# A state-space scan in a one-core network: B and C repeated by DMA, scan input in PSUM, convolution by diagonal tap matrices on TensorE

## What was changed

- The feed reads B from SBUF and writes one buffer in PSUM (three banks, 1104 columns); the scan reads its input there. The feed of a state is no longer issued ahead of the scan of the state before.
- The product of a state waits for the feed of the next state, not for its own scan alone.
- The whole projection of x (dt, B, C) is stored by ScalarE in float32, written to HBM, and B and C are read back repeated over 128 partitions, four states to a DMA. The selecting products on TensorE, the splitting on VectorE and the copies of C on ScalarE are gone.
- The convolution becomes four TensorE products for each channel group with diagonal matrices of the taps over a padded copy; GpSimd makes the matrices once a layer. The VectorE taps are gone.
- The skip is written back into PSUM, and the gate moves from GpSimd to VectorE.

```diff
     "project out": 14,
-    "square": 1, "root": 3, "affine": 6, "first tap": (7, 7, 9), "silus": 10,
-    "low rank": 10, "store mid": 13, "soften": 12,
-    "centre": 0, "eps": 2, "scale": 5, "convolve": (7, 8, 9), "split": 10, "finish": 14, "mixed": 15, "skip": 2,
-    "gate": 5,
+    "square": 1, "root": 3, "affine": 6, "store": (7, 7, 8, 10, 10, 10, 10, 10, 10),
+    "store x": 10, "soften": 12,
+    "centre": 0, "eps": 2, "scale": 5, "finish": 14, "mixed": 15, "skip": 1,
+    "taps": 5,
...
+        fed_in = psum[:, 3:6].rearrange("p b c -> p (b c)")[:, 0:DT3 * CT]
+        hs = sb("states", [128, 2, DT3 * CT])
...
+            def repeat_states(n, c, q):
+                if not is_first(n):
+                    sp.wait_ge(fed, DS * (n - 1) + QS * (q + 1))
+                    sp.wait_ge(produced, DS * (n - 1) + QS * (q + 1))
+                states = slice(QS * q, QS * (q + 1))
+                for tile, first, landed in ((bt, 0, b_landed[q]), (ct, DS, c_landed[q])):
+                    rows = bc_rows[c % 2, first + QS * q:first + QS * (q + 1)]
+                    sp.dma_start(tile[:, states], rows.unsqueeze(0).broadcast_to([128, QS, CT])).then_inc(landed, 16)
+
+            def chunk_loads(n, l, c):
+                sp.wait_ge(xd_stored, n + 1)
+                sp.dma_start(bc_rows[c % 2], xd[0:2 * DS]).then_inc(bc_written, 16)
+                sp.wait_ge(bc_written, 16 * n + 16)
...
             def project_in(n, l, m):
...
+                bank = banks[6 + m % 2][:, 0:CT]
+                if DT3 <= m < 2 * DT3:
+                    if m == DT3:
+                        pe.wait_ge(taps_ready, l + 1)
+                    d = m - DT3
+                    for k in range(DCONV):
+                        mm = pe.matmul(bank.rearrange("p (b t) -> p b t", t=T), taps[:, d, k], padded[:, d, :, k:k + T],
+                                       start=(k == 0), stop=(k == DCONV - 1))
...
+            def store_x(n):
                 act.wait_ge(x_summed, n + 1)
                 act.wait_ge(dt_summed, DT3 * n + 1)
-                act.activation(dtr[low, :], banks[6][low, 0:CT], ACT.Copy).then_inc(dtr_stored, 1)
...
+                act.activation(xd[:], banks[6][0:XD, 0:CT], ACT.Copy).then_inc(xd_stored, 1)
...
-            def add_skip(n, l, c):
+            def add_skip_and_gate(n, l, c):
                 dve.wait_ge(reduced, DS * (n + 1) + 1)
                 dve.wait_ge(out_landed, 16 * l + 16)
+                for d in range(DT3):
+                    dve.scalar_tensor_tensor(banks[d][:, 0:CT], xa[:, c % 2, d], skip[:, d:d + 1], banks[d][:, 0:CT],
+                                             ALU.mult, ALU.add).then_inc(skipped, 1)
                 dve.wait_ge(out_summed, n + 1)
+                dve.wait_ge(in_stored, Z * (n + 1))
                 for d in range(DT3):
-                    dve.scalar_tensor_tensor(yg[:, d], xa[:, c % 2, d], skip[:, d:d + 1], banks[d][:, 0:CT],
-                                             ALU.mult, ALU.add).then_inc(skipped, 1)
+                    dve.wait_ge(skipped, DT3 * n + d + 2)
+                    last = dve.tensor_tensor(yg[:, d], banks[d][:, 0:CT], zs[:, c % 2, d], ALU.mult)
+                last.then_inc(gated, 1)
...
             def feed(n, c, s):
                 i = DS * n + s
-                dve.wait_ge(b_spread, i + 1)
+                dve.wait_ge(b_landed[s // QS], 16 * n + 16)
                 if s == 0:
                     dve.wait_ge(dtx_ready, n + 1)
-                if not (is_first(n) and s < DEEP):
-                    dve.wait_ge(scanned, i - DEEP + 1)
-                dve.tensor_tensor(dbx[:, s % DEEP].rearrange("p (d t) -> p d t", d=DT3), dtx[:, c % 2],
-                                  banks[3 + s % 2][:, 0:CT].unsqueeze(1).broadcast_to([128, DT3, CT]), ALU.mult).then_inc(fed, 1)
+                if not (is_first(n) and s == 0):
+                    dve.wait_ge(scanned, i)
+                dve.tensor_tensor(fed_in.rearrange("p (d t) -> p d t", d=DT3), dtx[:, c % 2],
+                                  bt[:, s].unsqueeze(1).broadcast_to([128, DT3, CT]), ALU.mult).then_inc(fed, 1)
...
-                    dve.tensor_tensor_scan(hs[:, s % DEEP], da[:, s % DEEP].rearrange("p d b t -> p (d b t)"), dbx[:, s % DEEP], 0.0,
+                    dve.tensor_tensor_scan(hs[:, s % 2], da[:, s % DEEP].rearrange("p d b t -> p (d b t)"), fed_in, 0.0,
                                            ALU.mult, ALU.add).then_inc(scanned, 1)
...
             def states(n, l, c):
                 for s in range(DS):
                     i = DS * n + s
-                    pool.wait_ge(scanned, i + 1)
-                    pool.wait_ge(c_stored, i + 1)
+                    if is_last(n) and s == DS - 1:
+                        pool.wait_ge(scanned, i + 1)
+                    else:
+                        pool.wait_ge(fed, i + 2)
+                    pool.wait_ge(c_landed[s // QS], 16 * n + 16)
```

## The computation

```python
xz = einsum('bld,ed->ble', u, in_proj_w)          # u: normed stream, 64 sequences x 23 steps x 192
x, z = split(xz, 2, axis=-1)                      # 384 channels each
xp = pad(x, ((0, 0), (D_CONV - 1, 0), (0, 0)))
x = silu(sum(conv_w[:, k] * xp[:, k:k + L, :] for k in range(D_CONV)) + conv_b)
dt, Bm, Cm = split(einsum('bld,ed->ble', x, x_proj_w), [DT_RANK, DT_RANK + D_STATE], axis=-1)
dt = softplus(einsum('blr,dr->bld', dt, dt_proj_w) + dt_proj_b)
def step(h, xs):                                  # 16 states for each channel
    dA = exp(dt_t[:, :, None] * A)
    h = dA * h + (dt_t * x_t)[:, :, None] * B_t[:, None, :]
    return h, einsum('bds,bs->bd', h, C_t)
y = (scan(step) + x * D_skip) * silu(z)
out = einsum('bld,ed->ble', y, out_proj_w)
```

## Baseline

| | before |
|---|---|
| time, median of 3 | 2528.8 us (2526.3 to 2532.45) |
| profiled execution, its own time | 2531.89 us |
| profiled span | 2530.1 us |
| VectorE (DVE) busy, whole span | 1741.8 us (69%) |
| GpSimd (POOL) busy | 967.2 us (38%) |
| ScalarE (ACT) busy | 951.1 us (38%) |
| TensorE (PE) busy | 1793.7 us (71%) |
| scan, L1735, x256 | 812.0 us, mean 3172 ns |
| feed, L1721, x256 | 329.2 us, mean 1286 ns |
| product, L1772, x256 | 701.1 us, mean 2742 ns |
| DMA over 40 slices | between 0 and 216 GB/s |

### One profiled run, no edit

One profiled execution on the slowest core, in us unless ns is written; L12 is line 12 of the kernel. 1 busy time (PEld: TensorE's weight loads), 2 busy tenths in 40 slices (PEclk: granted clock), 3 DMA queues, 4 the chain that ended last, 5 costly groups with the idle time before them and its releaser, 6 DMA issues. The chain is left out here.

```text
span 2530.1 us, 23877 instructions
## 1 busy us (share of the span) xinstructions
PE 1793.7 (71%) x7388; PEld 1136.7 (45%) x7388; DVE 1741.8 (69%) x1739; ACT 951.1 (38%) x1953; POOL 967.2 (38%) x463
## 2 busy tenths in 40 slices
PE   7988882888367766766766766767667666673993
PEld 3566772455233433433433433333333333352993
DVE  3155532111469998998998998998998998932442
ACT  0132232111145445444544544544544535321331
POOL 3122213000414544544554554554554554813003
PEclk9898875889578888888988988988988978875997
DMA  9100001232200000000000000000000000033112
GB/s 216 59 1 0 0 0 44 71 90 60 65 0 1 1 0 12 0 0 5 2 0 11 0 0 7 1 0 11 1 0 5 1 0 0 0 75 126 37 41 68
DMA packets 34635, 64.08 MB, mean 25 GB/s; under 512 B 6988, under 2 KB 28512, under 8 KB 33304
## 3 DMA queue, kind: packets, MB, share of 16 engines
q1 hardware_dynamic: 27875, 50.93, 7.6%
q0 software_dynamic: 6656, 11.91, 1.6%
HBM read 45.59 MB, written 17.20 MB: 25 GB/s over the span
## 5 line engine op out<-in xcount | busy, mean ns | idle before, releaser
L1772 POOL TENSOR_TENSOR c_states<-states,c_repeated 128x1104 f32<-128x1104 f32 x256 | 701.1, 2742 | 760.0 <-DVE states L1735 740.9
L1735 DVE TENSOR_TENSOR_SCAN states<-decay,state_in 128x1104 f32<-128x1104 f32 x256 | 812.0, 3172 | 8.5 <-issue 8.5
L1502 PE MATMUL banks<-c_states,const_ident 128*128 128x368 f32 x1536 | 636.6, 559 | 158.2 <-DVE y L1704 83.2
L1502 PEld LDWEIGHTS banks<-c_states,const_ident 128*128 128x128 f32 x1536 | 335.5, 226 | 351.8 <-DVE y L1704 89.1
L1621 ACT ACTIVATE decay<-dt,a_neg 128x352 f32<-128x352 f32 x768 | 393.3, 576 | 106.8 <-DVE dt L1677 106.0
L1721 DVE TENSOR_TENSOR state_in<-dt_x,banks 128x1104 f32<-128x1104 f32 x256 | 329.2, 1286 | 16.1 <-PE banks L1490 13.0
L1627 ACT ACTIVATE c_repeated<-banks 128x368 f32<-128x368 f32 x256 | 119.9, 468 | 304.6 <-PE banks L1495 304.0
L1429 PE MATMUL banks<-ss_un,layer_in 96*128 96x368 f32 x384 | 152.6, 540 | 76.3 <-DVE conv_sum L1649 44.3
L967 DVE TENSOR_TENSOR moe_expert_hidden<-moe_gate_silu,banks 128x460 f32<-128x460 f32 x32 | 20.3, 633 | 202.9 <-ACT moe_gate_silu L949 202.9
L1429 PEld LDWEIGHTS banks<-ss_un,layer_in 96*128 96x128 f32 x384 | 77.8, 213 | 148.9 <-DVE conv_sum L1649 65.6
L1495 PE MATMUL banks<-bc_parts,const_spread 96*128 96x368 bf16 x256 | 91.1, 356 | 65.9 <-ACT c_repeated L1627 65.9
(11 more groups left out here) (248 smaller groups left out, 2498.0 us busy)
## 6 DMA issues: line engine op xcount, KB each, us to landing
signal<-in_x SPq DMA_DIRECT2D x4, 2109.4 KB, 16.4
moe_expert_in<-in_moe_in SPq DMA_DIRECT2D x8, 768.0 KB, 7.5
moe_all_in<-in_moe_in SPq DMA_DIRECT2D x1, 4608.0 KB, 24.3
moe_all_out<-in_moe_out SPq DMA_DIRECT2D x1, 4608.0 KB, 35.8
moe_expert_out<-in_moe_out SPq DMA_DIRECT2D x8, 384.0 KB, 9.1
slots<-zeros SPq DMA_DIRECT2D x1, 2880.0 KB
moe_slot_rows<-slots SPq DMA_DIRECT2D x30, 96.0 KB, 1.9
results<-moe_tile_results SPq DMA_DIRECT2D x30, 96.0 KB, 1.6
```

The costliest lines, as they stand in the source:

```text
L1502: mm = pe.matmul(banks[d][:, 0:CT], consts["ident"][:], prod[:, s % DEEP, d * CT:(d + 1) * CT], start=(s == 0), stop=(s == DS - 1))
L1735: dve.tensor_tensor_scan(hs[:, s % DEEP], da[:, s % DEEP].rearrange("p d b t -> p (d b t)"), dbx[:, s % DEEP], 0.0, ALU.mult, ALU.add).the ...
L1772: pool.tensor_tensor(prod[:, s % DEEP].rearrange("p (d t) -> p d t", d=DT3), hs[:, s % DEEP].rearrange("p (d t) -> p d t", d=DT3), cs[:, s ...
```

## Measured

The edit saved 7.6% of the run time.

The changed kernel takes 2337.35 us (median of 4, 2333.28 to 2342.09) against 2528.66 us before (median of 4; the 2528.8 us ahead is the median of 3): ratio 0.9243, 95% interval 0.9222 to 0.9264, 191 us less.

The account below looks back on a forecast made before the run. The state-space stage, where VectorE and GpSimd take turns, was taken as the bound: 74 plus 7 us a chunk, 81 x 16 = 1296 us against 1485, so 190 us go and about 10 return; 2345 us, between 2250 and 2435.

Parts of the forecast that it names:

- this mechanism: State-space stage: with its input in PSUM the scan keeps 2.45 us beside the product; a state costs 3.85 us.
- The sum for a chunk: State-space stage, per chunk: 74 us of states and other VectorE steps plus 7 us of returning wait, 81 us.
- the other steps: VectorE, per chunk: finishing dt, norm, skip, residual, about 10.5 us, and the gate, three 0.55 us operations moved from GpSimd.
- part of the freed wait returns: Scan of state 11, per chunk: waits for a decay made after x's projection is stored, behind TensorE's convolution, gates, projection; 7 us.
- The 10 us for B at the first chunk: First chunk of the state-space stage: it waits for B from HBM, so about 10 us of the gain return.
- The way to the slower side: Repeated B and C, 6 MB a chunk, move at 65 GB/s: 93 us a chunk, about 2545 us; slower 0.06.

## Looking back

### Why the prediction was right

**The main cause.** A VectorE instruction that reads two operands from SBUF and a GpSimd product (states times C) don't run at the same time in this kernel. Before, that pair was scan and product: they took turns at 2.45 and 2.5 us, the products stood 4.92 us apart, and the feed was hidden. After, the scan reads one operand from PSUM, and the product is held until the two-operand feed is over, so scan and product run together (the scans took 2453 to 2455 ns, all 256) and a state costs feed plus scan, 3.91 us. The scans alone fell from 812.0 to 628.1 us, 184 of the 190 us that the stage lost; the other gains and losses nearly cancel. The prediction named this mechanism and said 3.85. With either half undone the gain is not only lost: with the scan's input back in SBUF the kernel took 2743.5 us, with the product released by its own scan 2754.2 us, both over 400 us more than the changed kernel's 2337.35 and over 200 more than the 2528.7 before. The halves need each other because the feed, too, has moved its B operand from PSUM to SBUF: beside a product it took 1.27 us before, and 3.68 us with the product released by its own scan. What either half would do in the kernel before, whose feed reads B from PSUM, was not tried.

The Trainium skill states this rule in "SBUF — State Buffer", section "Who interferes with whom": a VectorE instruction with two SBUF inputs contends with a GpSimd instruction that reads SBUF, the one that issues first holds the port, and the other blocks fully. The traces agree, and show both orders: the product 0.02 us ahead stretched the feed from 1.32 to 3.68 us, and a scan 0.05 us ahead stretched the product from 2.52 to 4.72 us. The loser ended 1.17 us (feed) and 2.31 us (product) after the winner, a little less than its own length, so the two hardly overlapped.

One such collision is left in the changed kernel. Once a layer GpSimd makes the matrices of the taps, and the feed beside it is stretched:

```profile
1006.39 2.77 POOL L1710 TENSOR_TENSOR conv_taps<-const_ident,layer_conv 128x1536 f32<-128x1536 f32 x1
1006.43 3.91 DVE L1676 TENSOR_TENSOR banks<-dt_x,b_repeated 128x1104 f32<-128x1104 f32 x1
```

This happens three times in the stage and costs some 8 us (an estimate, 3 x 2.6), about half of the 15 us by which the feeds grew.

**Where the 190 us come from.** They lie in the stage from the first feed to the end of the last scan (1482 us before, 1292 after). As durations on VectorE within it, from the two traces:

| | before us | after us | difference |
|---|---|---|---|
| scans | 812.0 | 628.1 | -183.9 |
| the first subtraction of the dt rounding, stretched by a product before (15 of 16 chunks; the first one's lies ahead of the stage) | 52.6 | 19.6 | -33.0 |
| taps (the same 15) | 75.3 | 0 | -75.3 |
| splitting of B and C (the same 15) | 28.9 | 0 | -28.9 |
| wait for x's projection ahead of the splitting | 64.2 | 0 | -64.2 |
| wait of feeds for B from TensorE | 13.0 | 0 | -13.0 |
| feeds | 329.2 | 344.2 | +15.0 |
| gate (the last chunk's lies behind the stage) | 0 | 21.5 | +21.5 |
| wait of scans for decays | 0 | 110.8 | +110.8 |
| wait of the skip for the last reduction | 0 | 14.5 | +14.5 |

The sum is about -236 us. The remaining +46 us are found by difference and were not taken apart; the timelines show hand-overs of that order (some 59 us, an estimate from the medians): feed to scan was -0.08 us (the two overlapped) and is +0.03, scan to feed was -0.08 and is +0.10 where nothing stands between (medians), since each now waits for the other's result.

**The sum for a chunk was right**: 81 us was forecast and 80.8 measured. The agreement to 0.2 us is partly luck: the states came to 16 x 3.91 = 62.6 us where 61.6 were forecast, the other steps to some 11 where 12 were forecast, and the waits for decays to 6.9 where 7 were.

**That part of the freed wait returns was right in size; the reason given was partly wrong.** Before, VectorE waited 64.2 us in all for x's projection. The prediction put 7 us a chunk of waiting on the scan of state 11 in its place, since ScalarE makes its decay only behind the store of x's projection, and TensorE must first do the convolution, gates and projection. The scans' waits for decays came to 110.8 / 16 = 6.9 us a chunk. With three of four taps left out on TensorE they fell to 56.1 us in all and the time by 63 us, so those three taps are half of it. The other half stayed: between two decays ScalarE still has two table loads, gates and the store to do, and still waits 5.7 us for TensorE; which of these sets it was not tried. But that the decay stands behind that store does not make the total: with the store moved behind it the time was 2339.8 us and the waits 110.9 us, since 2.8 us of the wait went to the scan of state 13.

**The 10 us for B at the first chunk was wrong.** The prediction added them because the first chunk's feed would wait for B from HBM. No feed waited for a transfer:

```profile
719.38 0.34 SPq L1403 DMA_DIRECT2D b_repeated<-bc_rows  x1
...
728.23 1.31 DVE L1635 TENSOR_TENSOR dt_x<-dt,conv_silu 128x1104 f32<-128x1104 f32 x1
729.64 1.32 DVE L1676 TENSOR_TENSOR banks<-dt_x,b_repeated 128x1104 f32<-128x1104 f32 x1
```

The first repeated rows were issued at 719.4 us, and such a transfer lands in 5.2 us (median), while the dt steps of VectorE ran until 729.5 us: the way through HBM lies beside the dt chain. The first scan starts no later than before, at 731.0 against 733.5 us. This term is about as large as the 8 us between 2345 and 2337. The prediction's own terms add up to some 2349 us (2529 - 190 + 10), a little above the 2345 it names.

**The way to the slower side did not come.** It was that the 6 MB of repeated B and C of a chunk move at only 65 GB/s, which would take 93 us a chunk. But 6 MB in 80.8 us are 75 GB/s, the profile shows 69 to 85 GB/s in long stretches of the stage (370 us each), and neither VectorE nor GpSimd waits for B or C in it. A transfer of four states of B (736 KB) lands in 5.2 us, which is 145 GB/s, and one of C in 6.8 us, medians.

**What the taps were worth.** In the kernel before, leaving out the 80.4 us of taps alone gave about 62 us (ratio 0.9753), with 29 us of longer scans and 19 us less of the wait for x's projection: part of the taps' time had been hidden in the turns of scan and product. So the removal of VectorE work is a real part of the gain, but the taps can't give the whole of it, and their time does not come off one for one. What the splitting and its wait are worth alone was not tried.

### What to carry to other kernels

Where two engines take turns, write down for each instruction pair whether they collide, and order the work so that the instruction that has to run alone is the shortest; here the feed of 1.3 us in place of the scan of 2.45 us. Operand placement and release order belong together: with either one undone the changed kernel was slower than the kernel before. And before counting work that leaves an engine, see what it was hiding: the next wait (here for a decay) and longer neighbours give part of it back.

### What was unexpected of the hardware

A collision shows up in the length of the loser, not in its idle time, and a lead of some hundredths of a microsecond was enough to win: the same product is 2.52 us long, or 4.72 us when the scan was 0.05 us ahead of it, and a feed is 1.32 us long, or 3.68 us when a product was 0.02 us ahead of it. The scan itself takes 2453 ns at its shortest and 2455 at its longest in 256 executions with its input in PSUM, while the DMA moved 69 to 85 GB/s into the same SBUF; in the kernel before it took between 2441 and 4699 ns.
